# Two feed-forward layers around an attention layer on one core: the low-rank product U by z opens the sums of four hidden tiles instead of closing them

### Which function is being tuned?

```python
def _bitlinear(x, w_latent):
    scale = clip(mean(abs(w_latent), axis=1, keepdims=True), 1e-05, None)
    tern = clip(round(w_latent / scale), -1.0, 1.0)
    return x @ (tern * scale).T

def _L0_ffn_ref(x, fast_b, w_fc, w_proj, u, v, gate):      # x (8, 1024, 256), hidden 1024, rank 16
    h = _bitlinear(x, w_fc) + gate * (x @ v.T @ fast_b.T @ u.T)
    r = maximum(h, 0.0)
    return _bitlinear(r * r, w_proj)

def _L0_attn_ref(x, W1, b1, w2, b2, Wc, bc):
    h = tanh(einsum('btd,ed->bte', x, W1) + b1)
    s = (einsum('btd,od->bto', h, w2) + b2)[..., 0]
    e = exp(s - max(s, axis=1, keepdims=True))
    ctx = cumsum(e[..., None] * x, axis=1) / cumsum(e, axis=1)[..., None]
    return tanh(einsum('btk,dk->btd', concatenate((ctx, x), axis=2), Wc) + bc)

x = x + 0.5 * _L0_ffn_ref(_layernorm(x), ...)
x = x + _L0_attn_ref(_layernorm(x), ...)
x = x + 0.5 * _L0_ffn_ref(_layernorm(x), ...)
```

### Which lines change?

The visit of a quad moves from behind the quad's sixteen ups to their front: it claims all four banks, waits for `zt`, and writes them (`start=True`); the ups are added to it, and the last matmul of each tile closes its sum and signals `up_done`, tile by tile. The table of slots is another one, too: norm, turn (transposes) and z of most groups stand a slot or less earlier, z of the first group has one weight block's transposes behind it that stood before it, and other steps are placed anew. The diff is cut to part of the table; the rest of it is whole.

```diff
@@ -40,201 +40,203 @@
...
 SLOTS = {
     "first": {
...
-        -13.3: [("weights", "A", 0, 4)],
-        -12.6: [("turn", "A", 0, 0)],
-        -12.3: [("weights", "A", 0, 5)],
-        -11.3: [("weights", "A", 0, 6), ("stats", "A", 0, 1), ("weights", "A", 0, 7)],
-        -10.9: [("load", "A", 1, 1)],
-        -8.6: [("z", "A", 0, 0)],
-        -8.3: [("norm", "A", 0, 1), ("split", "A", 0, 1)],
-        0.1: [("turn", "A", 0, 1), ("weights", "A", 0, 8)],
-        0.4: [("weights", "A", 0, 9)],
-        1.1: [("weights", "A", 0, 10), ("weights", "A", 0, 11), ("stats", "A", 1, 0)],
-        4.1: [("norm", "A", 1, 0)],
-        6.4: [("z", "A", 0, 1)],
-        9.7: [("weights", "A", 0, 12), ("turn", "A", 1, 0)],
-        11.7: [("stats", "B", 0, 0)],
-        12.1: [("stats", "A", 1, 1)],
...
+        -16.3: [("factors", "A", 0, 0)],
+        -14.3: [("turn", "A", 0, 0)],
+        -13.9: [("warm", "A", 0, 1)],
+        -13.6: [("stats", "A", 0, 1)],
+        -11.3: [("weights", "A", 0, 5)],
+        -10.9: [("weights", "A", 0, 6)],
+        -9.6: [("z", "A", 0, 0)],
+        -4.3: [("norm", "A", 0, 1)],
+        -2.3: [("split", "A", 0, 1)],
+        -0.3: [("weights", "A", 0, 7)],
+        0.1: [("weights", "A", 0, 8), ("weights", "A", 0, 9)],
+        0.4: [("weights", "A", 0, 10)],
+        0.7: [("stats", "A", 1, 0)],
+        1.7: [("turn", "A", 0, 1)],
+        4.7: [("z", "A", 0, 1)],
+        5.4: [("weights", "A", 0, 11)],
...
     "full": {
...
-        0.7: [("norm", "A", 2, 1)],
...
+        1.1: [("norm", "A", 2, 1)],
...
         4.4: [("turn", "A", 2, 1)],
...
-        5.7: [("z", "A", 2, 1)],
...
+        5.4: [("z", "A", 2, 1), ("score", "B", 1, 0)],
...
-        9.1: [("norm", "D", 0, 0), ("score", "B", 1, 1)],
...
-        12.1: [("turn", "D", 0, 0), ("crest", "B", 1, 0)],
...
+        9.4: [("norm", "D", 0, 0), ("score", "B", 1, 1)],
...
+        11.7: [("turn", "D", 0, 0)],
...
-        13.7: [("mix", "C", 1, 0), ("mix", "C", 1, 1), ("z", "D", 0, 0)],
...
+        13.4: [("z", "D", 0, 0)],
+        13.7: [("mix", "C", 1, 0), ("mix", "C", 1, 1), ("mix", "C", 1, 2), ("mix", "C", 1, 3)],
...
         26.4: [("total", "C", 1, 0)],
...
     "last": {
...
-        49.4: [("norm", "D", 2, 1)],
-        52.1: [("turn", "D", 2, 1)],
-        54.4: [("z", "D", 2, 1)],
...
+        48.1: [("norm", "D", 2, 1)],
+        51.7: [("turn", "D", 2, 1)],
+        53.4: [("z", "D", 2, 1)],
...
@@ -302,7 +304,7 @@
         g = group_number(phase, b, half)
         about = dict(group=g, tile=HT * g + j, j=j, kind=phase, half=half, batch=b)
         first, i = s - j % QUAD, j % QUAD
-        own = [Step("up", **about)] + ([Step("visit", **about)] if i == QUAD - 1 else [])
+        own = ([Step("visit", **about)] if i == 0 else []) + [Step("up", **about)]
         quads.setdefault(first, []).extend(own)
         for name, when in (("relu", at_relu(i)), ("square", at_square(i)), ("down", at_down(i))):
             at.setdefault(round(first + when, 2), []).append(Step(name, **about))
@@ -312,13 +314,16 @@
     for s, todo in sorted(at.items()):
         for asked in todo:
             if isinstance(asked, Step):
-                out.append(on_bank(asked) if asked.name == "up" else asked)
-                if asked.name == "up":
-                    bank_of[asked.tile] = asked.bank
+                out.append(asked)
+                if asked.name == "visit":
+
+                    there = [on_bank(Step("up", tile=asked.tile + i)) for i in range(QUAD)]
+                    bank_of.update((use.tile, use.bank) for use in there)
+                    asked.banks, asked.before = tuple(use.bank for use in there), sum((use.before for use in there), [])
+                elif asked.name == "up":
+                    asked.bank = bank_of[asked.tile]
                 elif asked.name == "relu":
                     asked.bank = bank_of[asked.tile]
-                elif asked.name == "visit":
-                    asked.banks = tuple(bank_of[asked.tile - QUAD + 1 + i] for i in range(QUAD))
                 if asked.name == "down" and asked.j == HT - 1:
                     out.append(Step("land", kind=asked.kind, half=asked.half, batch=asked.batch, group=asked.group))
                 continue
@@ -1063,22 +1068,23 @@
                     elif s.name == "up":
                         n = s.group % 2
                         cols = slice(s.j * P, (s.j + 1) * P)
-                        if s.group == 0 and s.j % (HT // 2) == 0:
-                            pe.wait_ge(blocks_copied, UP_BLOCKS[2 * s.j // HT])
-                        claim(pe, s.before)
                         for k in range(KT):
                             for x_half in (xh, xl):
-                                nc.tensor.matmul(work[s.bank][:, :], fcT[:, k, cols], x_half[n][:, k, :],
-                                                 start=(k == 0 and x_half is xh), stop=False)
+                                last = nc.tensor.matmul(work[s.bank][:, :], fcT[:, k, cols], x_half[n][:, k, :],
+                                                        start=False, stop=(k == KT - 1 and x_half is xl))
+                        last.then_inc(up_done, 1)
                     elif s.name == "visit":
-                        if s.j == QUAD - 1:
+                        if s.group == 0:
+                            pe.wait_ge(blocks_copied, UP_BLOCKS[2 * s.j // HT])
+                        if s.j == 0:
                             wait(pe, zl_done, s.group + 1)
+                        claim(pe, s.before)
 
                         for i, there in enumerate(s.banks):
                             rows = slice(i % 2 * P // 2, (i % 2 + 1) * P // 2)
-                            cols = slice((s.j - QUAD + 1 + i) * P, (s.j - QUAD + 2 + i) * P)
+                            cols = slice((s.j + i) * P, (s.j + i + 1) * P)
                             nc.tensor.matmul(work[there][:, :], U[rows, cols], zt[s.group % 2][rows, :],
-                                             start=False, stop=True).then_inc(up_done, 1)
+                                             start=True, stop=False)
                     elif s.name == "down":
                         t, g = s.tile, s.group
                         wait(pe, r2l_done, t + 1)
```

More of the change, by code:

```diff
@@ L42 @@
     "first": {
[L43 to L58, removed]
-        -13.3: [("weights", "A", 0, 4)],
-        -12.6: [("turn", "A", 0, 0)],
-        -12.3: [("weights", "A", 0, 5)],
-        -11.3: [("weights", "A", 0, 6), ("stats", "A", 0, 1), ("weights", "A", 0, 7)],
-        -10.9: [("load", "A", 1, 1)],
-        -8.6: [("z", "A", 0, 0)],
-        -8.3: [("norm", "A", 0, 1), ("split", "A", 0, 1)],
-        0.1: [("turn", "A", 0, 1), ("weights", "A", 0, 8)],
-        0.4: [("weights", "A", 0, 9)],
-        1.1: [("weights", "A", 0, 10), ("weights", "A", 0, 11), ("stats", "A", 1, 0)],
-        4.1: [("norm", "A", 1, 0)],
-        6.4: [("z", "A", 0, 1)],
-        9.7: [("weights", "A", 0, 12), ("turn", "A", 1, 0)],
-        11.7: [("stats", "B", 0, 0)],
-        12.1: [("stats", "A", 1, 1)],
[38 rows of a table added]
         12.7: [("z", "A", 1, 0)],
-        13.1: [("masks", "A", 0, 0)],
-        13.4: [("weights", "A", 0, 13)],
-        13.7: [("load", "A", 2, 1)],
[1 row of a table added]
         15.1: [("norm", "B", 0, 0)],
[1 row of a table added]
         16.1: [("norm", "A", 1, 1)],
-        16.7: [("load", "A", 2, 0)],
-        17.4: [("turn", "B", 0, 0)],
[2 rows of a table added]
         18.4: [("turn", "A", 1, 1)],
-        18.7: [("hidden", "B", 0, 0, 0)],
-        19.1: [("hidden", "B", 0, 0, 1)],
[1 row of a table added]
         19.4: [("stats", "B", 0, 1)],
@@ L87 @@
         20.4: [("norm", "B", 0, 1)],
-        20.7: [("z", "A", 1, 1)],
-        21.7: [("norm", "A", 2, 0)],
[2 rows of a table added]
         23.4: [("turn", "B", 0, 1)],
[L91 to L95, removed]
[4 rows of a table added]
         29.7: [("exp", "C", 0, 0)],
@@ L98 @@
         30.4: [("mix", "C", 0, 1)],
[L99 to L105, removed]
-        34.4: [("base", "C", 0, 1)],
-        34.7: [("base", "C", 0, 2)],
-        35.1: [("pool", "C", 0, 0), ("pool", "C", 0, 1)],
-        35.7: [("gate", "C", 0, 0)],
@@ L110 @@
[L110 to L115, removed]
[16 rows of a table added]
     },
     "full": {
-        -28.6: [("load", "A", 3, 0)],
+        -19.6: [("load", "A", 3, 0)],
         -3.9: [("stats", "B", 1, 0)],
-        -0.6: [("norm", "B", 1, 0)],
-        -0.3: [("stats", "A", 2, 1), ("load", "A", 3, 1)],
+        -1.6: [("norm", "B", 1, 0)],
@@ L122 @@
+        -0.3: [("stats", "A", 2, 1)],
         0.1: [("turn", "B", 1, 0)],
-        0.7: [("norm", "A", 2, 1)],
-        3.7: [("stats", "B", 1, 1)],
+        1.1: [("norm", "A", 2, 1)],
+        2.7: [("load", "A", 3, 1)],
+        4.1: [("stats", "B", 1, 1)],
         4.4: [("turn", "A", 2, 1)],
-        4.7: [("hidden", "B", 1, 0, 1), ("hidden", "B", 1, 0, 0)],
```

(40 more changed lines are left out.)

### Where does the old version spend its time?

How to read it: one execution, slowest core, us unless ns; L and a number is a source line. 1 busy time by engine, 2 the same in 40 slices (tenths; PEclk the granted TensorE clock), 3 DMA queues, 4 the chain that set the end, 5 groups by cost and what they waited for, 6 DMA issues and landing times.

```text
span 789.4 us, 13780 instructions
## 1 busy us (share of the span) xinstructions
PE 761.5 (96%) x4730; PEld 645.3 (82%) x4730; DVE 650.9 (82%) x1668; ACT 578.0 (73%) x1025; POOL 70.1 (9%) x105
## 2 busy tenths in 40 slices
PE   3999999999999999999999999999999999999997
PEld 3788887888888878888888887898888887887886
DVE  5768897988699869988699886998878898989755
ACT  5798766767678677875777766876768875757985
POOL 1001100101010000101010010110101110000000
PEclk9999999999999999999999999999999999999999
DMA  8003000000210001100011000100000000000001
GB/s 250 28 1 134 1 2 1 1 1 1 55 54 1 1 2 53 55 1 0 2 54 54 1 1 12 51 20 2 1 27 28 1 1 1 12 17 28 27 27 54
DMA packets 10918, 21.02 MB, mean 27 GB/s; under 512 B 2512, under 2 KB 4192, under 8 KB 10848
## 3 DMA queue, kind: packets, MB, share of 16 engines
q1 hardware_dynamic: 9904, 18.04, 6.9%
q10 hardware_dynamic: 944, 2.10, 0.8%
HBM read 11.75 MB, written 8.39 MB: 26 GB/s over the span
## 4 chain that ended last, share of the span: by engine, by line
PE 82%; DVE 10%; ACT 5%; issue 2%; DMA 1%; DVEq 0%; ACTq 0%
PE bank L1071 28%; PE bank L1091 26%; PE bank L1125 11%; PE bank L1048 5%; PE bank L1080 5%; PE bank L1110 4%; PE bank L1059 3%; ACT r L699 2%; DVE r2l L897 2%; DVE xn L878 2%; DVE ffn L905 1%; DVE bn L864 1%; DMA fc_in<-in_L_ffn_w_fc_dram 1%; DVE hid L926 1%; DVE xl L885 1%
## 5 line engine op out<-in xcount | busy, mean ns | idle before, releaser
L1091 PE MATMUL bank<-projT,r2h 128*128 128x256 f32 x1024 | 254.1, 287 | 0.3 <-DVE r2l L897 0.3
L1091 PE MATMUL bank<-projT,r2l 128*128 128x256 f32 x1024 | 247.0, 279 | 0.0
L897 DVE TENSOR_TENSOR r2l<-r,r2h 128x512 fp32r<-128x512 f32 x256 | 174.8, 688 | 63.1 <-ACT r L709 62.4
L699 ACT ACTIVATE r<-bank,fc_scale 128x512 f32<-128x512 f32 x256 | 156.1, 688 | 96.1 <-PE bank L1080 94.0
L1091 PEld LDWEIGHTS bank<-projT,r2h 128*128 128x128 f32 x1024 | 192.5, 188 | 18.2 <-issue 13.1
L1071 PE MATMUL bank<-xh,fcT 128*128 128x512 f32 x512 | 203.6, 398 | 1.4 <-ACT proj_row L683 1.3
L1071 PE MATMUL bank<-xl,fcT 128*128 128x512 f32 x512 | 202.5, 396 | 0.0
L1091 PEld LDWEIGHTS bank<-projT,r2l 128*128 128x128 f32 x1024 | 192.6, 188 | 2.6
L709 ACT ACTIVATE r<-r 128x512 f32<-128x512 f32 x256 | 162.0, 633 | 8.1
L706 ACT ACTIVATE r2h<-r 128x512 fp32r<-128x512 f32 x256 | 160.3, 626 | 0.0
L1071 PEld LDWEIGHTS bank<-xh,fcT 128*128 128x128 f32 x512 | 96.2, 188 | 22.5 <-ACT proj_row L683 1.7
(11 more groups left out here) (119 smaller groups left out, 951.6 us busy)
## 6 DMA issues: line engine op xcount, KB each, us to landing
out_dram<-X SPq DMA_DIRECT2D x32, 256.0 KB, 2.2
X<-in_L_attn_x_dram SPq DMA_DIRECT2D x15, 512.0 KB, 5.5
proj_in<-in_L_ffn_w_proj_dram ACTq DMA_DIRECT2D x1, 1024.0 KB, 10.6
X<-in_L_attn_x_dram ACTq DMA_DIRECT2D x1, 512.0 KB, 5.4
fc_in<-in_L_ffn_w_fc_dram SPq DMA_DIRECT2D x1, 512.0 KB, 6.5
fc_in<-in_L_ffn_w_fc_dram ACTq DMA_DIRECT2D x1, 512.0 KB, 7.8
X<-in_L_attn_Wc_dram SPq DMA_DIRECT2D x1, 512.0 KB, 4.9
X<-in_L_attn_W_dram SPq DMA_DIRECT2D x1, 256.0 KB, 8.8
```

The lines of the kernel that those rows point to most:

```text
L699: nc.scalar.activation(r[t % QUAD][:, :], work[s.bank][:, :], ACT.Relu, scale=fc_scale[:, s.j:s.j + 1]).then_inc(relu_done, 1)
L897: nc.vector.tensor_tensor(r2l[t % R2][:, :], r[t % QUAD][:, :], r2h[t % R2][:, :].bitcast(F32), ALU.subtract).then_inc(r2l_done, 1)
L1091: last = nc.tensor.matmul(acc[c // 2][:, (c % 2) * D:(c % 2 + 1) * D], half[t % R2][:, c * P:(c + 1) * P], projT[:, s.j, :], start=(s.j == ...
```

### How long did it take before?

| | before |
|---|---|
| median of 3 runs | 790.53 us (790.46 to 790.67) |
| profiled execution, its own time | 791.13 us |
| its span | 789.4 us |
| granted TensorE clock, mean | 0.998 |
| TensorE matmul (PE) busy | 761.5 us, 96% |
| TensorE weight load (PEld) busy | 645.3 us, 82% |
| VectorE (DVE) busy | 650.9 us, 82% |
| ScalarE (ACT) busy | 578.0 us, 73% |
| chain that ended last, by engine | PE 82%, DVE 10%, ACT 5%, issue 2%, DMA 1% |

### What was predicted before the run?

The prediction took TensorE to bound the kernel, busy for 761.5 of 789.4 us. Its terms, -3.3 -0.8 +0.7 -1.0 = -4.4 us, gave 786.1 us, between 782.5 and 790.5.

### Did it help?

Faster: a run takes 0.65% less time than it did.

The changed kernel takes 785.45 us (785.43 to 785.50, six runs) against 790.61 us for the kernel before, measured beside it: a ratio of 0.9935, 95% interval 0.9922 to 0.9948. It is faster, by 5.2 us; 786.1 had been forecast.

A forecast was written before the change was run, and what follows sets the result against it.

The forecast's parts named there:

- The mechanism that it named for the gain: In each quad: with the products first, the first tile completes after four ups, relus spread out and banks come free sooner.
- Mixes behind a quad: Seven waits of the mixes for a relu, 3.8 us in all, should go almost entirely; 3.3 us counted.
- The running total: Three waits of the running total, 2.9 us, which hang on VectorE's order; 0.8 us counted as gain.
- The start: First products wait for z's transposed halves: 1.7 us lost, less 0.4 for block transposes; with the second quad, +0.7 us.
- the second quad's wait: At the start, the second quad's wait for ScalarE, 1.3 us, may shrink by half.
- The end: The 64 downs behind the last quad lose 1.4 us to late, queued relus; 1.0 us counted back.
- strongest way to slower: Products claim four banks at once and need z; 64 quads each wait about 0.1 us, +6.4 us, 792.5; slower 0.14.

### Why was the prediction right, and where its steps missed?

The forecast was 786.1 us by the sum -3.3 (mixes) -0.8 (running total) +0.7 (start) -1.0 (end). The change measured 785.45 against 790.61 us. The mechanism that it named for the gain is the one that the runs show. One source of gain and one of loss were missing from the sum, each over 2 us; that they nearly cancelled is luck.

**The main cause** is that a tile's bank is released as soon as the tile's own four ups are through, while the other tiles are still being summed. With each relu made to wait for all four tiles of its quad, and nothing else altered, the changed kernel took 833.9 instead of 785.45 us. In the kernel before, the U by z products came last, so the relus ran as one burst behind the quad, and the next user of a bank waited for its first. In the profile of the kernel before that is the line `PE bank L1125 <- ACT r L699: 3.8, 7, 0.5`; after, it is gone, though seven mixes still stand directly behind a quad. The 48.5 us are not the size of the gain: with the new table and the old order of products the kernel took 803.65 us, so in this table the new order is worth 18.2 us.

**Mixes behind a quad.** The prediction counted 3.3 us back of the seven waits, from the 3.8 us of the wait table. By start times the seven mixes came 0.70 us late each, 4.9 us, and after not at all. Of each 0.70 us, 0.09 is the way back from 64-row tiles, which the ups pay now, so that 4.3 us were won. The mechanism was right, its size too low: the prediction took something off the 3.8 us, and a wait booked with 0.54 us made its mix 0.61 us late.

**The running total.** It was put at 0.8 us and gave 0.9 (3.4 to 2.5 us late). With the order alone it stayed at 3.2 us, with the table alone at 3.3; no run shows which part of the two together shortened it.

**The start.** The prediction let the first visit wait for `zt` until about 27.3 us. It started at 26.85, but in an execution that was 0.5 us ahead from its first matmul on (11.53 against 12.06 us), so the wait came as forecast. Of the second quad's wait, 1.7 us by start times, 0.3 was left. But the next z and the third quad's visit came 0.8 us late each, which was not in the sum. Together the first 46 us lost 1.8 us instead of 0.7. The 0.5 us of the first matmul is no part of the gain: the kernel before with only some mixes put later, from about 120 us on, began at 11.49 us too.

**The end.** It was put at 1.0 us, and 1.4 came: the 64 downs behind the last quad took 7.4 us from first to last instead of 8.8. Of this, 0.1 us is only the switch back from 64-row tiles, which now stands before the ups; 1.3 us is the late relus.

**What was missing.** The prediction named no gain at the transposes, which were late by 2.8 us and then by 0.6 (0.9 with the new order alone, 4.2 with the new table alone, which points to the order), and no bank wait at the head of a quad after the start, though it raised the four-bank claim as its strongest way to slower. Three visits wait there, by 2.7 us in all, two of them 1.15 us each for the mix that stands directly ahead. The way to slower, 64 visits waiting 0.1 us each, did not come: the visits cost what they cost before. From the first visit matmul to the next full-width one it took 0.66 us before and 0.67 after, and entering them cost 0.09 us on either side. The Trainium skill says, in TensorEngine Tiling (Array Packing), Key Properties, that "changing tiling mode (not just tile) drains the TensorE". By that rule both orders pay one way in and one way out per quad, and the traces agree: 0.09 us at each of the 64 entries before, and at the 58 after at which nothing else was late.

**What the prediction did not see at all** is how large the terms are whose difference it estimated. The order of products alone, with the old table of slots, took 831.5 us, 41 more than before, because the visits waited 25.3 us for `zt` and more for banks, and forty ups behind such waits ran at half the clock, 7.8 us. The table alone took 803.65 us, 13 more, because it puts 22 steps instead of seven where they meet the burst of relus, and they came 16.0 us late instead of 4.9. Only together do they give 785.45. That the sum could put the quads' heads behind the start at nothing rests on the new table, which moves z, hidden, mix and gates too. Moving z and what leads to it is not enough: the new order with the old table and only these steps moved took 822.1 us. Which of the other moves bring the remaining 37 us was not separated; that stays open.

Nor were the early waits free to be had otherwise. In the kernel before, with the seven mixes put behind the next down, the time rose to 795.5 us: the 4.9 us behind the quads went, but the running total, which needs the mixes, came 9.3 us late instead of 3.4, and behind two of its waits TensorE ran at half the clock, 3.0 us more.

### What carries over to other kernels?

A product that is added to several accumulators belongs at the front of their sums if its operand can be ready in time: each accumulator then completes alone, and its reader frees the bank while TensorE works on the next. Check two rows first: who waits directly behind the group of sums, and how long before the group the operand is written, since what is at the front waits for it and for all the banks at once. An order of work and the table that places everything around it are one change; halves of it can each lose far more (here 41 and 13 us) than the whole gains (5 us), so measure them together, and read a wait's price from start times, as a removed wait may only move.

### What did the hardware show that was not expected?

A wait of TensorE can cost more than its length. In the kernel with the new order and the old table a visit waited 2.5 us, and the ups behind it ran at about half the rate, 0.43 us from start to start instead of 0.23. The timeline there, and the windows before, within and behind that stretch (length, PE busy us with its count, granted clock, DMA share, GB/s):

```profile
153.18 1.22 PE L1084 MATMUL bank<-zt,U 64*128 64x512 f32 x4 [2.50 <-DVE zt L893]
...
154.92 0.63 PE L1071 MATMUL bank<-xl,fcT 128*128 128x512 f32 x1
155.35 0.63 PE L1071 MATMUL bank<-xh,fcT 128*128 128x512 f32 x1
```

```profile
145.00:150.50 5.50, 5.03 (x40) 1.00 0.00 0
150.50:153.00 2.50, 0.18 (x2) 0.84 0.00 0
153.00:158.80 5.80, 5.62 (x15) 0.50 0.01 3
159.00:164.00 5.00, 5.00 (x38) 1.00 0.00 0
```

The granted clock was 1.00 before the wait, fell before its end (0.84 in the mean of 150.5 to 153.0), was 0.50 (1.2 of 2.4 GHz) from 153.0 to 158.8, and 1.00 again behind. Forty ups of that kernel came 0.19 us late in this way, 7.8 us of its 41. Waits of 1.91 us did the same in the kernel before with its mixes put later.

The length of a wait alone does not tell: a wait of 1.25 us of the same kernel, at 228 us, had no such stretch behind it, and neither had a longer one, 3.07 us at the second quad (timeline, and the window behind it):

```profile
37.48 0.73 PE L1084 MATMUL bank<-zt,U 64*128 64x512 f32 x4 [3.07 <-DVE W1l L845]
```

```profile
37.50:41.50 4.00, 4.00 (x18) 1.00 0.02 4
```

The changed kernel, whose longest wait behind the first quad is 1.00 us, has no such stretch. The Trainium skill describes this in TensorE: Matmul & The Clock Gate, What's actually happening: a gate lets through half or all of the clock's pulses by how busy TensorE has been. By that rule a stretch follows idle time; the trace agrees where 0.50 stands right behind 2.50 us of waiting, and the 1.00 behind 3.07 us stays unexplained here.
